# Sums of the token blocks on VectorE alone in the feed-forward part of a gated cross-attention layer

## The edit

- All token-block sums (`lower_rows` and `t4_row` on GpSimd before, `upper_rows` on VectorE) are on VectorE, in `combine_right`; the low part of t1 and t3 is a step of its own (`split_t13_lo`) that is placed behind other work.
- The low parts of the second `hidden` weight chunk (`split_w12_lo`, f = 1) go from GpSimd to VectorE.
- The first two left operands of chunk 2 (A11, A12) are split before the last token block, on ScalarE and VectorE; the other five stay behind it.
- The low parts of the last two w3 blocks (`split_w3_lo`, 2 and 3) go from GpSimd to VectorE.
- The row b3 is loaded once all attention tiles have the first bias row, and is scaled before the feed-forward part; so `lin1_sb` moves to another address.

```diff
--- before.py
+++ after.py
@@ -224,7 +224,7 @@
         left_raw = at("left_raw", [P, len(PRODUCTS), HALF], F32, attn_at + 14 * KB)
         z_sb = at("z_sb", [P, HALF], F32, attn_at + 28 * KB)
         u3_sb = at("u3_sb", [P, HALF], F32, attn_at + 30 * KB)
-        lin1_sb = at("lin1_sb", [P, HALF], F32, tmp_at)
+        lin1_sb = at("lin1_sb", [P, HALF], F32, tmp_at + 12 * KB)
 
         t13_hi = at("t13_hi", [P, KB4, PTOK], F32R, m_at)
         t13_lo = at("t13_lo", [P, KB4, PTOK], F32R, lo_at)
@@ -492,6 +492,9 @@
                     half, k = divmod(i, 2)
                     sp.dma_start(w3_raw_block[i], w3_v[k, half]).then_inc(w3_in[i], 16)
 
+                sp.wait_ge(bias_added, (q + 1) * TILES)
+                alone(sp)
+                sp.dma_start(bias_row[:, :], b3).then_inc(brow_in, 16)
                 sp.wait_ge(w_ready, w_at(q, GROUPS - 1, W_G))
                 alone(sp)
                 load_w12(0)
@@ -524,8 +527,6 @@
                     alone(sp)
                     load_w3(i)
                 sp.wait_ge(hid_ready, hid_at(q, FC - 1, 1))
-                alone(sp)
-                sp.dma_start(bias_row[:, :], b3).then_inc(brow_in, 16)
                 sp.wait_ge(w3_ready[0], q + 1)
                 sp.wait_ge(x1_stored, (q + 1) * (16 * TILES))
                 alone(sp)
@@ -597,21 +598,6 @@
                 nc.gpsimd.tensor_tensor(w12_lo[f][:, u, :, :].rearrange("p c n -> p (c n)"), w12_raw[0][:, u, :],
                                         w12_hi[f][:, u, :, :].rearrange("p c n -> p (c n)").bitcast(F32),
                                         ALU.subtract).then_inc(w12_ready[u], 1)
-
-            def lower_rows(q, c):
-
-                if c == 0:
-                    pool.wait_ge(w_free, w_ln2(q, W_LN + W_CREDIT))
-                else:
-                    pool.wait_ge(t2_raw_ready, q * KB4 + c)
-                    pool.wait_ge(t4_raw_ready, q * KB4 + c)
-                nc.gpsimd.tensor_tensor(rows_sb[:, 1, :], xt_hi[:, KB4 + c, :].bitcast(F32),
-                                        xt_lo[:, KB4 + c, :].bitcast(F32), ALU.add).then_inc(rows1_ready, 1)
-
-            def t4_row(q, c):
-                pool.wait_ge(t2_raw_ready, q * KB4 + (c + 1))
-                nc.gpsimd.tensor_tensor(t4_raw[:, c, :], rows_sb[:, 1, 0:HALF], t2_raw[:, c, :], ALU.subtract)\
-                    .then_inc(t4_raw_ready, 1)
 
             def combine_left(q, f):
 
@@ -645,18 +631,12 @@
                     pool.wait_ge(o_free, q * (2 * ST_PASS) + (2 * t + 2 + CREDIT))
                     nc.gpsimd.tensor_tensor(acc[:, t, :], acc[:, t, :], bias_row[:, :], ALU.add)\
                         .then_inc(bias_added, 1)
-                for f in range(CF):
-                    for u in range(2):
-                        split_w12_lo(q, f, u)
-                for c in range(KB4):
-                    lower_rows(q, c)
-                    t4_row(q, c)
+                for u in range(2):
+                    split_w12_lo(q, 0, u)
+                scale_row(q, 1)
                 for f in range(CF, FC):
                     combine_left(q, f)
                 split_w3_lo(q, 0)
-                scale_row(q, 1)
-                for i in (2, 3):
-                    split_w3_lo(q, i)
                 for n in range(F2N):
                     s, half = n % RES, F2_ORDER[n][1]
                     pool.wait_ge(resid_in[s], q * (16 * in_slot[s]) + (16 * (n // RES) + 16))
@@ -1154,13 +1134,15 @@
                 split_t13_hi(q, 0)
                 silu(q, 0, 1)
                 split_t13_hi(q, 1)
+                split_t13_hi(q, 2)
+                for name in PREPARED[:2]:
+                    split_left_hi(q, CF, name)
                 silu(q, 1, 0)
-                split_t13_hi(q, 2)
                 split_t13_hi(q, 3)
                 act.wait_ge(t2_raw_ready, q * KB4 + KB4)
                 act.wait_ge(lin_ready, q * (2 * CF) + 2)
                 nc.scalar.activation(t2_hi[:, :, :], t2_raw[:, :, :], ACT.Copy).then_inc(t2_hi_ready, 1)
-                for name in PREPARED:
+                for name in PREPARED[2:]:
                     split_left_hi(q, CF, name)
                 silu(q, 1, 1)
                 act.wait_ge(t4_raw_ready, q * KB4 + KB4)
@@ -1377,30 +1359,46 @@
                 normalise_odd_tokens(q, 1)
                 normalise_odd_tokens(q, 3)
 
-            def upper_rows(q, c):
-
+            def split_w12_lo(q, f, u):
+                dve.wait_ge(w12_hi_ready[u], q * CF + (f + 1))
+                nc.vector.tensor_tensor(w12_lo[f][:, u, :, :].rearrange("p c n -> p (c n)"), w12_raw[0][:, u, :],
+                                        w12_hi[f][:, u, :, :].rearrange("p c n -> p (c n)").bitcast(F32),
+                                        ALU.subtract).then_inc(w12_ready[u], 1)
+
+            def combine_right(q, c):
+
+                at = q * KB4 + (c + 1)
+                r11, r12 = rows_sb[:, 0, 0:HALF], rows_sb[:, 0, HALF:]
+                r21, r22 = rows_sb[:, 1, 0:HALF], rows_sb[:, 1, HALF:]
                 if c == 0:
                     dve.wait_ge(w_free, w_ln2(q, W_LN + W_CREDIT))
                 else:
+                    dve.wait_ge(t4_raw_ready, q * KB4 + c)
+                nc.vector.tensor_tensor(rows_sb[:, 1, :], xt_hi[:, KB4 + c, :].bitcast(F32),
+                                        xt_lo[:, KB4 + c, :].bitcast(F32), ALU.add).then_inc(rows1_ready, 1)
+                if c > 0:
                     dve.wait_ge(t13_ready, q * KB4 + c)
                 nc.vector.tensor_tensor(rows_sb[:, 0, :], xt_hi[:, c, :].bitcast(F32), xt_lo[:, c, :].bitcast(F32),
                                         ALU.add).then_inc(rows0_ready, 1)
-
-            def combine_right(q, c):
-
-                at = q * KB4 + (c + 1)
-                upper_rows(q, c)
                 dve.wait_ge(rows0_ready, at)
-                r11, r12 = rows_sb[:, 0, 0:HALF], rows_sb[:, 0, HALF:]
-                r22 = rows_sb[:, 1, HALF:]
                 nc.vector.tensor_tensor(r11, r12, r11, ALU.subtract).then_inc(t1_raw_ready, 1)
                 dve.wait_ge(rows1_ready, at)
                 dve.wait_ge(t1_raw_ready, at)
                 nc.vector.tensor_tensor(r12, r22, r12, ALU.subtract).then_inc(t13_raw_ready, 1)
                 nc.vector.tensor_tensor(t2_raw[:, c, :], r22, r11, ALU.subtract).then_inc(t2_raw_ready, 1)
-                dve.wait_ge(t13_hi_ready, at)
+                dve.wait_ge(t2_raw_ready, at)
+                nc.vector.tensor_tensor(t4_raw[:, c, :], r21, t2_raw[:, c, :], ALU.subtract).then_inc(t4_raw_ready, 1)
+
+            def split_t13_lo(q, c):
+                dve.wait_ge(t13_hi_ready, q * KB4 + (c + 1))
                 nc.vector.tensor_tensor(t13_lo[:, c, :], rows_sb[:, 0, :], t13_hi[:, c, :].bitcast(F32),
                                         ALU.subtract).then_inc(t13_ready, 1)
+
+            def split_w3_lo(q, i):
+
+                dve.wait_ge(w3_hi_ready, q * 4 + (i + 1))
+                nc.vector.tensor_tensor(w3_lo_block[i], w3_raw_block[i], w3_hi_block[i].bitcast(F32),
+                                        ALU.subtract).then_inc(w3_ready[i], 1)
 
             def split_left_lo(q, f, name):
 
@@ -1510,15 +1508,23 @@
 
                 gated_chunk(q, 0, 0)
                 combine_right(q, 0)
+                for u in range(2):
+                    split_w12_lo(q, 1, u)
+                split_t13_lo(q, 0)
                 combine_right(q, 1)
                 gated_chunk(q, 0, 1)
+                split_t13_lo(q, 1)
                 combine_right(q, 2)
+                split_t13_lo(q, 2)
+                for name in PREPARED[:2]:
+                    split_left_lo(q, CF, name)
                 gated_chunk(q, 1, 0)
                 combine_right(q, 3)
+                split_t13_lo(q, 3)
                 dve.wait_ge(t2_hi_ready, q + 1)
                 nc.vector.tensor_tensor(t2_lo[:, :, :], t2_raw[:, :, :], t2_hi[:, :, :].bitcast(F32),
                                         ALU.subtract).then_inc(t2_ready, 1)
-                for name in PREPARED:
+                for name in PREPARED[2:]:
                     split_left_lo(q, CF, name)
                 gated_chunk(q, 1, 1)
                 dve.wait_ge(t4_hi_ready, q + 1)
@@ -1565,12 +1571,12 @@
                     if ahead:
                         split_left_lo(q, f + 1, "S4")
                     else:
-                        dve.wait_ge(w3_hi_ready, q * 4 + 2)
-                        nc.vector.tensor_tensor(w3_lo_block[1], w3_raw_block[1], w3_hi_block[1].bitcast(F32),
-                                                ALU.subtract).then_inc(w3_ready[1], 1)
+                        split_w3_lo(q, 1)
                     gated(q, f, 1, lin1_sb[:, :])
                 for i in range(2):
                     split_h2_lo(q, 1, i)
+                for i in (2, 3):
+                    split_w3_lo(q, i)
                 for n, (t, half) in enumerate(F2_ORDER):
                     s = n % RES
```

## The program it belongs to

```python
def ffn(x, w12, b12, w3, b3):                     # x [4, 512, 1024], w12 [2048, 1024], w3 [1024, 1024]
    x12 = jnp.einsum('bsk,mk->bsm', x, w12) + b12
    x1, x2 = jnp.split(x12, 2, axis=-1)
    return jnp.einsum('bsm,nm->bsn', silu(x1) * x2, w3) + b3

x = x + jnp.tanh(g_xattn[0]) * attention(layernorm(x), ctx, Wq, bq, Wkv, bkv, Wo, bo)
x = x + jnp.tanh(g_ffn[0]) * ffn(layernorm(x), w12, b12, w3, b3)
```

## Where the time went without the edit

| what | us |
|---|---|
| median of 3 runs | 1631.2 (1630.7 to 1634.22) |
| the profiled execution | 1631.55 |
| its span in the profile | 1629.8 |
| TensorE matmul (PE) busy | 1567.7 (96%) |
| VectorE (DVE) busy | 1043.4 (64%) |
| ScalarE (ACT) busy | 509.3 (31%) |
| GpSimd (POOL) busy | 278.8 (17%) |

### Profiler output for the unedited kernel

The page is one execution under the profiler, slowest core; times in us unless marked ns, Lnnn a source line. Parts: engine busy times, 40 slices in busy tenths (PEclk is TensorE's granted clock), DMA queues, the critical chain, the costliest instruction groups (busy, mean ns, idle before and its releaser), DMA issues.

```text
span 1629.8 us, 24507 instructions
## 1 busy us (share of the span) xinstructions
PE 1567.7 (96%) x9232; PEld 1320.3 (81%) x9232; DVE 1043.4 (64%) x1946; ACT 509.3 (31%) x878; POOL 278.8 (17%) x158
## 2 busy tenths in 40 slices
PE   7999999999999997997999999999999999799798
PEld 7987888888888886885888788888888887688687
DVE  7866666666667978553347666666666687866332
ACT  3623213223223434333433213313313344333300
POOL 5231000000000144234212200000000013522421
PEclk9999999999999998998999999999999999899899
DMA  9433023023021312206414303303203021111332
GB/s 330 147 145 114 30 83 113 19 94 113 11 102 33 117 39 77 77 28 219 152 66 172 114 1 113 110 2 113 99 14 113 33 104 52 52 52 52 116 104 78
DMA packets 53613, 146.75 MB, mean 90 GB/s; under 512 B 7024, under 2 KB 11312, under 8 KB 53552
## 3 DMA queue, kind: packets, MB, share of 16 engines
q1 hardware_dynamic: 48304, 130.97, 22.6%
q10 hardware_dynamic: 4480, 12.85, 2.2%
q0 software_dynamic: 768, 2.10, 0.3%
HBM read 126.99 MB, written 18.91 MB: 90 GB/s over the span
## 4 chain that ended last, share of the span: by engine, by line
PE 88%; DVE 6%; POOL 2%; ACT 1%; issue 1%; DMA 1%; SPq 0%; DVEq 0%; POOLq 0%
PE ps_s L677 9%; PE ps_s L679 9%; PE ps_s L678 9%; PE ps_o L677 8%; PE ps_o L679 8%; PE ps_o L678 8%; PE ps_t L677 4%; PE ps_t L678 4%; PE ps_t L679 4%; PE ps_w L722 4%; PE ps_w L730 3%; PE ps_t L730 3%; PE ps_s L722 3%; PE ps_w L677 2%; PE ps_w L678 2%; PE ps_w L679 2%
## 5 line engine op out<-in xcount | busy, mean ns | idle before, releaser
L677 PE MATMUL ps_s<-work_hi,xt_hi 128*128 128x256 f32 x1024 | 292.6, 286 | 1.1 <-DVE work_lo L1315 1.1
L679 PE MATMUL ps_s<-work_hi,xt_lo 128*128 128x256 f32 x1024 | 289.7, 283 | 0.0
L678 PE MATMUL ps_s<-work_lo,xt_hi 128*128 128x256 f32 x1024 | 289.6, 283 | 0.0
L1487 DVE SCALAR_TENSOR_TENSOR acc<-ps_o,tanh_g,acc 128x512 f32<-128x512 f32 x256 | 190.6, 747 | 45.5 <-PE ps_o L679 36.7
L677 PE MATMUL ps_o<-work_hi,pt_hi 128*128 128x512 f32 x512 | 210.5, 411 | 1.5 <-DVE acc L1487 1.3
L677 PEld LDWEIGHTS ps_s<-work_hi,xt_hi 128*128 128x128 f32 x1024 | 195.9, 191 | 15.4 <-issue 9.7
L679 PE MATMUL ps_o<-work_hi,pt_lo 128*128 128x512 f32 x512 | 200.7, 392 | 0.0
L678 PE MATMUL ps_o<-work_lo,pt_hi 128*128 128x512 f32 x512 | 199.8, 390 | 0.0
L678 PEld LDWEIGHTS ps_s<-work_lo,xt_hi 128*128 128x128 f32 x1024 | 196.1, 192 | 2.5
L679 PEld LDWEIGHTS ps_s<-work_hi,xt_lo 128*128 128x128 f32 x1024 | 196.1, 191 | 0.0
L1352 DVE TENSOR_TENSOR probs<-ps_s,sbias 128x256 f32<-128x256 f32 x128 | 54.3, 425 | 202.8 <-PE ps_s L679 202.6
(11 more groups left out here) (233 smaller groups left out, 3329.6 us busy)
## 6 DMA issues: line engine op xcount, KB each, us to landing
wo_sb<-wo SPq DMA_DIRECT2D x32, 1024.0 KB, 5.7
wq_sb<-wq_t SPq DMA_DIRECT2D x14, 2048.0 KB, 7.9
w_raw<-w SPq DMA_DIRECT2D x32, 512.0 KB, 4.6
wkv_sb<-wkv SPq DMA_DIRECT2D x16, 512.0 KB, 7.3
acc<-x ACTq DMA_DIRECT2D x16, 512.0 KB, 7.2
x_scratch<-acc SPq DMA_DIRECT2D x16, 512.0 KB, 2.6
resid<-x_scratch SPq DMA_DIRECT2D x32, 256.0 KB, 2.7
out<-resid SPq DMA_DIRECT2D x32, 256.0 KB, 2.0
```

What stands on the lines that cost most here:

```text
L677: pe.matmul(ps, w_hi_ap, m_hi_ap, start=first, stop=False)
L678: pe.matmul(ps, w_hi_ap, m_lo_ap, start=False, stop=False)
L679: return pe.matmul(ps, w_lo_ap, m_hi_ap, start=False, stop=last)
L1487: nc.vector.scalar_tensor_tensor(out=acc[:, t, cols], in0=ps_o[half][:, :], scalar=tanh_g[:, 0:1], in1=acc[:, t, cols], op0=ALU.mult, op1= ...
```

## Timing with the edit

The changed kernel takes 1583.3 us (median, 1582.97 to 1583.91), the kernel before 1631.66 us beside it. The span fell from 1629.8 to 1582.2 us, the mean granted TensorE clock rose from 0.986 to 0.999 of full speed, and TensorE's busy time fell from 1567.7 to 1559.9 us with as many matmuls (9232). GpSimd's busy time fell from 278.8 to 215.1 us; VectorE's hardly moved (1043.4 to 1046.1 us), though it took over GpSimd's work.

What follows compares the result with a forecast made beforehand. TensorE, busy for 96% of the span, was taken to set the time, its idle time being the stake. Gains of 19 + 6.5 + 12 = 37.5 us gave 1594 us, within 1585 to 1604; faster 0.96.

Steps and rivals of the forecast that it cites:

- Front stretch: Before the first block product, each pass: 9.2 us wait and some 1.9 us slow clock vanish; about 19 us gained in all.
- reserve: At the third block product: 1.5 us a pass left for its operand coming late.
- VectorE's chain: Before the block products: four blocks, the second weight's low parts and gated products fill about 35 us, beside TensorE's work.
- Back stretch, second pass: Wait for the first residual tile: nothing competes with its load, nearly 10 us plus 2 us slow clock go, 12 us gained.
- Back stretch, first pass: Wait for the first residual tile: its 9.55 us load beside the next pass's input loads stays; some 6.5 us gained.
- The rival: Token-block sums on VectorE stay at 3.30 us beside GpSimd, 17 us more a pass; about 1640 us, slower 0.02.

## Review

### Why the forecast was too small

**Main cause of the measured gain.** The change takes away two stretches in each of the two passes in which TensorE had nothing to do, and the slow clock behind each. In the front stretch (before the first block product) it had waited 18.4 us in all, in the back stretch (before the third tile of the product with w3, for a residual tile) 21.3 us. After the change TensorE waits 0.2 us in the front stretch and not at all in the back one, and its busy time is 7.8 us lower (1567.7 to 1559.9 us) with as many matmuls: 39.5 + 7.8 = 47.3 of the 47.6 us by which the span fell. With the front part alone (b3 loaded and scaled late and the two w3 splits on GpSimd, as before) the kernel took 1610.68 us instead of 1632.34; the rest of the way to 1583.3 us is the back part.

**Front stretch: right, with a reserve that was not needed.** The forecast was that the sums on VectorE alone would fit beside TensorE's work, that 9.2 us a pass and about 1.9 us of slow clock would vanish, and that 1.5 us a pass would come back as a late third product: 19 us. The front part alone measured 21.7 us. TensorE waited 0.2 us, once, for the third product's operand, so nearly all of the 3 us of reserve stayed a gain. The slow clock was near the forecast: the trace of the kernel before has 8 and 12 matmul steps of 0.43 instead of 0.23 us behind the two waits, 20 x 0.2 = 4.0 us against 3.8. VectorE's chain was forecast at about 35 us and took 35.7 (584.35 to 620.09 us); the terms that the forecast named for it add up to some 30 us only (four blocks at 6.4, 2.4 for the weight's low parts, gated products of 0.75), and t2's low part of 2.3 us and the first left operands of 1.3, which it did not name, are part of the rest. The main piece is taking the sums of the lower token blocks and the t4 differences from GpSimd: with them put back there the kernel took 1597.2 us, because GpSimd then made the weight sums behind the token sums and the third product waited 5 us a pass. Splitting the first two weight operands early is worth only about 3 us (1586.86 us without it). These two, 13.9 and 3.6 us, do not fill the 21.7; the move of the second `hidden` weight's low parts to VectorE was not undone alone, so its share stays open.

**Back stretch, second pass: right.** The forecast was nearly the whole 10 us and 2 us of slow clock. The wait of 10.0 us is gone entirely, and with it 7 matmul steps of 0.43 us, about 1.4 us.

**Back stretch, first pass: the step that failed.** The forecast said that the residual load takes 9.55 us beside the next pass's input loads and that this stays, so that only 6.5 us of the 11.3 would be gained and none of the slow clock. The 9.55 us is a row of the chain of waits, and it was read as the time to the first residual tile. Three tiles are loaded together, and the row is the last of them to land. The three loads from issue to landing, in the kernel before, then in the changed one:

```profile
DMA to landing us min/median/max: 6.3/8.1/9.5
```

```profile
DMA to landing us min/median/max: 4.5/6.5/7.5
```

TensorE needs the first tile only. It landed 6.3 us after its issue before the change, behind the bias row's load on the same queue, and 4.5 us after it now. GpSimd's sum takes 1.96 us (1.3 for the sum behind it; VectorE's last split still ran until 740.25) and VectorE's 0.75 us, and the bank is free at 742.26 us; the third tile's first matmul starts at 742.37 in TensorE's timeline. So no wait is left there, by about 0.1 us: at the old 6.3 us some 1.7 us would have stayed (an estimate from these times). 11.3 us and about 2 us of slow clock (9 steps of 0.43 us and one of 0.59) were gained where 6.5 were forecast, nearly 7 of the missing 10.9 us. Most of the rest is the reserve at the third product.

**The load was not what held the back stretch.** GpSimd's queue was: b3's scaling, two w3 splits of 4.5 us each and the residual sum ran one after the other without a pause, in the kernel before:

```profile
749.47 2.85 POOL L591 TENSOR_SCALAR bias_row<-bias_row,tanh_g 128x1024 f32<-128x1024 f32 x1 [17.95 <-DMA bias_row<-b]
752.40 8.96 POOL L639 TENSOR_TENSOR t_lo<-t_raw,t_hi 128x2048 fp32r<-128x2048 f32 x2
761.33 3.70 POOL L664 TENSOR_TENSOR resid<-resid,bias_row 128x512 f32<-128x512 f32 x3
```

The last residual tile landed at 755.29 us, inside the first split, so nothing waited for it, though the chain view names it. With only the late load and scaling put back TensorE waited 5.6 us in all (1591.81 us), with only the two splits put back 8.9 us (1596.63 us), with both 21.5 us (1610.68 us). TensorE's work on the first two tiles hides part of this line, once; so the two jobs cost 8.5 and 13.3 us alone and 27.4 together, and the full gain needed both moves.

**The rival did not come.** The way to a slower kernel was VectorE's sums staying at 3.30 us each beside GpSimd's weight sums. They averaged 1.60 and 1.49 us in the changed kernel: of the eight sums of the first pass five took 1.21 or 1.22 us, and three took 1.65 to 2.31 us, those beside GpSimd's four weight sums (597.51 to 601.47 and 608.42 to 612.26 us), which is all that GpSimd ran there.

### What to carry to other kernels

The row of the chain named the transfer that landed last of three; before a load is called the next limit, look at when the first piece lands that the waiting engine needs, and whether that engine was waiting at all. When a slow helper engine holds several jobs in line in front of one wait, price the whole line: undoing one job shows only what sticks out, and the full gain needs all of them moved. And a job moved off the helper also brings forward whatever stood behind it in that queue.

### What the runs showed of the hardware

In this kernel sums with two operands in SBUF did not run side by side on VectorE and GpSimd; they took turns. In the kernel before, GpSimd ran a sum and VectorE one of its own, begun inside it (timelines of GpSimd, then of VectorE):

```profile
594.67 3.19 POOL L608 TENSOR_TENSOR rows_sb<-xt_hi,xt_lo 128x1024 f32<-128x1024 f32 x1
...
602.58 3.20 POOL L608 TENSOR_TENSOR rows_sb<-xt_hi,xt_lo 128x1024 f32<-128x1024 f32 x1
```

```profile
604.10 2.76 DVE L1386 TENSOR_TENSOR rows_sb<-xt_hi,xt_lo 128x1024 f32<-128x1024 f32 x1
```

VectorE's sum that began at 595.64 us and took 3.30 us ended at 598.94, 1.08 us after GpSimd's at 597.86; the one at 604.10 ended at 606.86, again 1.08 us after GpSimd's 605.78. Alone the sum takes 1.22 us, so nearly all of it ran after GpSimd had finished. The Trainium skill, page "SBUF — State Buffer", section "SBUF: two separate sides", says that the pair of ports that the two engines share is an exclusive lock held for a whole instruction; this trace agrees.

Of two waits of 2.8 us one was followed by the slow clock and the other was not. With the b3 row loaded and scaled late TensorE stood idle for 2.81 us at the residual in the first pass; the first matmuls behind it ran at full speed, and then some at half (timeline of TensorE; the row's time is one matmul's, the steps between starts are 0.43 us):

```profile
744.95 0.50 PE L656 MATMUL ps_t<-t_hi,h_hi 128*128 128x512 f32 x1 [2.81 <-DVE resid L1585]
...
746.69 0.63 PE L656 MATMUL ps_t<-t_hi,h_hi 128*128 128x512 f32 x1
747.12 0.63 PE L657 MATMUL ps_t<-t_lo,h_hi 128*128 128x512 f32 x1
```

The granted clock was 0.69 from 745 to 748 us and 0.74 from 748 to 751. In the second pass of the same run the steps stayed at 0.23 us and the granted clock at 1.00 from 1508 to 1517 us:

```profile
1508.25 0.50 PE L656 MATMUL ps_t<-t_hi,h_hi 128*128 128x512 f32 x1 [2.77 <-DVE resid L1585]
...
1510.43 0.39 PE L656 MATMUL ps_t<-t_hi,h_hi 128*128 128x512 f32 x1
```

Behind the two waits of 1.6 us (left operands late) it stayed at 1.00 too; behind the two of 4.4 us (the w3 splits back on GpSimd) matmuls ran at 0.43 us. The steps of 0.43 and 0.23 us are the two levels, 1.2 and 2.4 GHz. The Trainium skill, page "TensorE: Matmul & The Clock Gate", section "Wait — 56ns, not 53.3ns?", gives 426.7 and 215.7 ns from start to start at 512 columns. The trace agrees with the first and shows 0.227 us for the second.
